# A DiT block in float32: causal attention with its split weights held in SBUF, and the seams between stages rearranged

### What is the reference?

```python
mod = (_silu(c) @ wmod)                      # 4 x (6 * 128): shift, scale, gate, twice
h = _layernorm(x) * (1 + ca) + sa            # x is (4, 1024, 128) float32
x = x + ga * _L0_attn_ref(h, ...)            # 16 heads of 64, causal, relative positions
h = _layernorm(x) * (1 + cb) + sb
x = x + gb * _L0_ffn_ref(h, ...)             # 2 layers: local attention (window 64), layernorm, GEGLU

# _L0_attn_ref
q, k, v = einsum('bsx,xAnh->Abnsh', input, w);  q = q + q_bias
a = einsum('bnqh,bnkh->bnqk', q, k) * h ** -0.5 + relative_causal(pos_scores)
a = softmax(where(mask, a, NEG_INF))
out = einsum('bnqk,bnkh->bqnh', a, v).reshape(b, s, n * h) @ out_kernel + out_bias
```

### What does the change do?

The split weights stay in SBUF: `whl` lives until the end of the attention, the projections read slices of it, and the two writes to HBM and all loads of `wts` and `wv` are gone. The loads of the setup are waited for in three groups, with the position tables first and the weights last. In the first layernorm the adding of the gated bias to X goes chunk by chunk into the loop. In the attention the look-ahead stops at the last head, and the last head's reciprocals are turned by TensorE, spread over 64 partitions by eight matmuls and multiplied in by VectorE. In the second layernorm VectorE writes the odd chunks of Z, and only the first layer's weights are loaded there; those of the second are prepared during the MLP of the first layer.

```diff
 def add_mod_and_weights(nc, m, i):
-            sp.dma_start(w3[:, :, :], i["qkv"].rearrange("x a n h -> x a (n h)")).then_inc(loaded, 16)
-            sp.dma_start(wqT[:, :, :], i["wqT"]).then_inc(loaded, 16)
-            sp.dma_start(posT[:, :, :], i["posT"]).then_inc(loaded, 16)
...
+            sp.dma_start(wqT[:, :, :], i["wqT"]).then_inc(pos_in, 16)
+            sp.dma_start(posT[:, :, :], i["posT"]).then_inc(pos_in, 16)
+            sp.dma_start(cT[:, :], i["cT"]).then_inc(mod_in, 16)
+            sp.dma_start(biasT[0:DH, :], i["biasT"]).then_inc(mod_in, 16)
+            sp.dma_start(wmod[:, :], i["wmod"]).then_inc(mod_in, 16)
+            sp.dma_start(w3[:, :, :], i["qkv"].rearrange("x a n h -> x a (n h)")).then_inc(qkv_in, 16)
...
-            sp.dma_start(parts[0], whl[:, :, 0, :].bitcast(F32)).then_inc(weights_out, 16)
-            sp.wait_ge(lo_ready, 1)
-            sp.dma_start(parts[1], whl[:, :, 1, :].bitcast(F32)).then_inc(weights_out, 16)
-            sp.wait_ge(weights_out, 32)
...
-            pe.wait_ge(loaded, 96)
+            pe.wait_ge(pos_in, 32)
...
-            dve.wait_ge(loaded, 96)
+            dve.wait_ge(mod_in, 48)
+            dve.tensor_scalar(m.bias[0:DH, :], biasT[0:DH, :], 1.0 / QKV_C, None, ALU.mult)
+            dve.wait_ge(qkv_in, 16)
 def add_layernorm(nc, m, name, src, scale, shift, dst, meanwhile=None):
+                elif n % 2 == 1:          # VectorE, normalise(n), dst == "Z"
+                    b, c = n // 2, CH * (n % 2)
+                    dve.wait_ge(norm_ready, n + 1)
+                    for rows, o in ((slice(0, 64), 0), (slice(64, P), 1)):
+                        dve.tensor_scalar(m.Z3[rows, b, c + o:c + o + CH], dev[rows, n, :], scale(n)[rows], shift(n)[rows],
+                                          ALU.mult, ALU.add)
...
                 if n < N:
                     deviation(n)
+                    if meanwhile:
+                        meanwhile["vector"](dve, n)
...
-            if meanwhile:
-                meanwhile["vector"](dve)
...
-                else:                     # ScalarE, finish(n)
+                elif n % 2 == 0:
 def prepare_attention(m, i):
+        def vector(dve, n):
+            x = m.X[:, CH * n:CH * n + CH]
+            dve.tensor_scalar(x, x, a.gate_bias[:, n // 2:n // 2 + 1], None, ALU.add)
 def add_attention(nc, m, i, dinv):
+        def wanted(it, h, u):
+            return it < ITERS - 1 or h == 0 or h < 3 and u < 2
...
-                        wh, wl = (wv[:, k, :, :].rearrange("p s w -> p (s w)") for k in range(2))
+                        wh, wl = (m.whl[:, pair:pair + 2, k, 3 * P:4 * P] for k in range(2))
...
-                    mm = three(bank[:, :], wts[p][:, 0, w, :], wts[p][:, 1, w, :], xh, xl)
+                    mm = three(bank[:, :], m.whl[:, pair, 0, cols], m.whl[:, pair, 1, cols], xh, xl)
...
                         def next_scores(u, s):
+                            if n == HEADS - 1 and u == NP4 - 1:
+                                return
...
             outputs((2, 4), SLOT - 1, 1)
-            pe.wait_ge(ot_ready, HEADS + 3)
+            pe.wait_ge(rcp_ready, HEADS)
+            pe.transpose(sc[1][0:TILES, 0:P], rcp[:, 1, :], m.ident[:, :]).then_inc(rcp_turned, 1)
+            pe.wait_ge(rcp_copied, 1)
+            for t in range(TILES):
+                mm = pe.matmul(sc[0][DH:P, P * t:P * t + P], m.sel[:, t, 0:DH].bitcast(F32), rcp_t[:, :], start=True, stop=True,
+                               skip_group_check=True)
+            mm.then_inc(rcp_spread, 1)
...
+            dve.wait_ge(rcp_turned, 1)
+            dve.tensor_copy(rcp_t[:, :], sc[1][0:TILES, 0:P]).then_inc(rcp_copied, 1)
             add_out(2 * HEADS + 1, slice(1, 3), 1)
+            dve.wait_ge(rcp_spread, 1)
+            dve.wait_ge(out_taken, 2 * HEADS + 2)
+            for c in range(2):
+                x = slice(CH * c, CH * c + CH)
+                dve.tensor_tensor(ot[DH:P, x], oh[DH:P, x], sc[0][DH:P, x], ALU.mult).then_inc(last_ready, 1)
...
-            pool.wait_ge(ot_ready, HEADS + 2)
-            normalise(HEADS - 1, 1)
-def load_layers(m, i):
+def load_layer(m, i, n):
+        def between(act, k):
+            if k == 4:
+                act.wait_ge(loaded, 16 * LOADS)
+                act.activation(w.wh[:, :], w32[:, :], ACT.Copy).then_inc(split_high, 1)
+                act.activation(w.w1h[:, :], w132[:, :], ACT.Copy).then_inc(split_high, 1)
         def gpsimd(pool):
-            pool.wait_ge(loaded, 16 * LOADS * DEPTH)
+            pool.wait_ge(loaded, 16 * LOADS)
...                               # the tables, then wl and w1l, of layer n alone
-def add_mlp(nc, m, layer, out=None):
+def add_mlp(nc, m, layer, out=None, meanwhile=None):
+                if meanwhile:
+                    meanwhile["between"](act, n)
...
+                    add_mlp(nc, m, layer, out if layer == DEPTH - 1 else None,
+                            load_layer(m, i, layer + 1) if layer < DEPTH - 1 else None)
```

More of the change, by code:

```diff
@@ L139, in _ @@
             dve.tensor_tensor(whl[:, :, 1, :], wc[:, :, :, :].rearrange("p q a w -> p q (a w)"),
-                              whl[:, :, 0, :].bitcast(F32), ALU.subtract).then_inc(lo_ready, 1)
-            dve.tensor_scalar(m.bias[0:DH, :], biasT[0:DH, :], 1.0 / QKV_C, None, ALU.mult)
+                              whl[:, :, 0, :].bitcast(F32), ALU.subtract)
             dve.wait_ge(pos_bias, 1)
@@ L248, in normalise @@
                     dve.tensor_scalar(dev[:, n, :], dev[:, n, :], scale(n), shift(n), ALU.mult, ALU.add).then_inc(mod_ready, 1)
+                elif n % 2 == 1:
[4 more added lines that the diff above has]
+                                          ALU.mult, ALU.add)
             if dst == "Z":
                 dve.memset(m.Z3[64:P, :, 0:1], 0.0)
+            if meanwhile:
+                meanwhile["first"](dve)
             for n in range(N + LAG):
@@ L397, in gpsimd, with first @@
             pool.wait_ge(settled, 2)
-        def vector(dve):
+        def first(dve):
             dve.tensor_scalar(a.gate_bias[:, :], m.mod[:, 2, :], m.vecs[:, 0:1], None, ALU.mult).then_inc(gates, 1)
@@ L403, in vector, with add_attention @@
             dve.wait_ge(gates, 1)
[L404 to L408, removed]
+        def vector(dve, n):
+            x = m.X[:, CH * n:CH * n + CH]
+            dve.tensor_scalar(x, x, a.gate_bias[:, n // 2:n // 2 + 1], None, ALU.add)
+        return {"sync": sync, "between": between, "first": first, "vector": vector, "gpsimd": gpsimd}
     return work
-def add_attention(nc, m, i, scratch, dinv):
+def add_attention(nc, m, i, dinv):
     ITERS = PAIRS // 2 * B
@@ L461, in projection, with banked @@
             return ("k", u - 2) if h % 2 == 0 else ("v", 2 * (h // 2) + u - 2)
+        def wanted(it, h, u):
+            return it < ITERS - 1 or h == 0 or h < 3 and u < 2
+        def banked(it, h, u):
+            done = len(FIRST) + NP4 * (SLOT * it + h) + u
+            return done - 2 if it == ITERS - 1 and h >= 2 else done
         def has_product(h, u):
@@ L514, in _ @@
                     for h in range(SLOT):
-                        reciprocals(SLOT * it + h, h % 2)
+                        if SLOT * it + h < HEADS - 1:
+                            reciprocals(SLOT * it + h, h % 2)
                         if (r, h) == (0, 0):
-                            load_wo(0, now)
+                            load_wo(0, group)
                         elif (r, h) == (0, 1):
[L519 to L525, removed]
+                            load_wo(1, group)
             for p in range(2):
-                sp.wait_ge(w_in[p], 16 * (PAIRS // 2 + 1))
                 sp.wait_ge(wo_in[p], 16 * (PAIRS // 2 + p))
-            sp.wait_ge(wv_in, 32 * (PAIRS // 2 + 1))
-            sp.wait_ge(rb_in, 16 * (HEADS + 1))
+            sp.wait_ge(rb_in, 16 * HEADS)
         @block.tensor
@@ L538, in three, with project @@
                 return pe.matmul(out, w_lo, x_hi, start=False, stop=True)
-            def project(bank, what, c, e, p, b):
+            def project(bank, what, c, e, pair, b):
                 chunk = 2 * b + (c if what != "v" else c // 2)
@@ L546, in project @@
                         tokens = slice(P * (2 * (c % 2) + x), P * (2 * (c % 2) + x) + P)
-                        out = bank[:, 2 * P * x:2 * P * x + 2 * P]
-                        wh, wl = (wv[:, k, :, :].rearrange("p s w -> p (s w)") for k in range(2))
+                        out = bank[:, 2 * P * x:2 * P * x + 2 * P].rearrange("p (s w) -> p s w", s=2)
+                        wh, wl = (m.whl[:, pair:pair + 2, k, 3 * P:4 * P] for k in range(2))
                         pe.matmul(out, xh[:, tokens], wh, start=True, stop=False)
@@ L626, in projected @@
                                     pe.wait_ge(kl_ready, 4 * g + 8)
+                                elif it == ITERS - 1 and h == 2:
+                                    pe.wait_ge(qf_ready, 2 * n + 2)
                                 else:
@@ L643, in projected @@
```

(87 more changed lines are left out.)

78 lines of the change are left out of this document (30 added, 48 removed).

### Where does the old version spend its time?

How to read it: one execution, slowest core, us unless ns; L and a number is a source line. 1 busy time by engine, 2 the same in 40 slices (tenths; PEclk the granted TensorE clock), 3 DMA queues, 4 the chain that set the end, 5 groups by cost and what they waited for, 6 DMA issues and landing times. The chain is left out here.

```text
span 2199.5 us, 41188 instructions
## 1 busy us (share of the span) xinstructions
PE 2036.7 (93%) x15377; PEld 1561.4 (71%) x15441; DVE 1570.0 (71%) x2761; ACT 1582.8 (72%) x3975; POOL 841.2 (38%) x623
## 2 busy tenths in 40 slices
PE   5699999999999999999999996599998889999978
PEld 3477777777777777777777772477776457777735
DVE  3666666666666666666666663599996569999947
ACT  2477767676776767677776765699998439999952
POOL 1533333333333333333333332455554115555520
PEclk9799999999999999999999997799999899999989
DMA  5000001100011000011100003011110001111101
GB/s 187 21 13 16 16 16 28 24 17 15 11 20 30 18 16 15 15 23 23 18 16 16 20 22 113 17 33 31 31 30 18 1 15 25 31 31 31 28 1 39
DMA packets 96794, 59.88 MB, mean 27 GB/s; under 512 B 71267, under 2 KB 79885, under 8 KB 96021
## 3 DMA queue, kind: packets, MB, share of 16 engines
q1 hardware_dynamic: 96596, 57.25, 10.9%
HBM read 34.16 MB, written 6.55 MB: 19 GB/s over the span
## 5 line engine op out<-in xcount | busy, mean ns | idle before, releaser
L723 ACT ACTIVATE p32A<-scA,nm 128x896 f32<-128x896 f32 (+3 forms) x257 | 245.3, 954 | 257.3 <-DVE nm L813 256.5
L875 POOL TENSOR_TENSOR qh<-qf,zero 128x512 fp32r<-128x512 f32 x130 | 135.1, 1039 | 583.7 <-DVE qf L785 583.7
L811 DVE TENSOR_TENSOR scA<-scA,nat 128x128 f32<-128x128 f32 x257 | 77.0, 300 | 302.6 <-PE scA L538 302.6
L813 DVE TENSOR_REDUCE nm<-scA 128x1 f32<-128x896 f32 (+3 forms) x257 | 263.3, 1025 | 8.8
L737 ACT ACTIVATE ptA<-turned 128x512 f32<-128x512 f32 (+3 forms) x512 | 245.0, 513 | 14.4 <-PE turned L575 14.0
L575 PE MATMUL turned<-ident,p32A 128*128 128x128 f32 x1664 | 247.8, 278 | 0.0
L1172 ACT ACTIVATE pb_l<-s_ps_l,nm_l,r_l 128x128 f32<-128x128 f32 x512 | 228.5, 468 | 13.2 <-DVE nm_l L1315 11.8
L883 POOL TENSOR_TENSOR ot<-oh,rb 64x1024 f32<-64x1024 f32 x65 | 154.7, 2380 | 215.6 <-DMA rb<-denominators 215.5
L575 PEld LDWEIGHTS turned<-ident,p32A 128*128 128x128 f32 x1664 | 186.5, 140 | 67.8 <-issue 65.3
L587 PE MATMUL po<-ptA,v 128*64 128x256 f32 (+1 forms) x1804 | 230.1, 365 | 0.0
L1360 POOL TENSOR_TENSOR pb_l<-pb_l,rs_l 128x512 f32<-128x512 f32 x128 | 160.3, 1252 | 128.8 <-DVE rs_l L1321 128.8
(11 more groups left out here) (202 smaller groups left out, 5441.8 us busy)
## 6 DMA issues: line engine op xcount, KB each, us to landing
rb<-denominators SPq DMA_DIRECT2D x64, 256.0 KB, 4.0
vs_l<-v_l SPq DMA_DIRECT2D x126, 128.0 KB, 2.3
split_weights<-whl SPq DMA_DIRECT2D x2, 2048.0 KB, 7.0
wts<-split_weights SPq DMA_DIRECT2D x10, 384.0 KB, 4.1
X<-in_xT_dram SPq DMA_DIRECT2D x1, 2048.0 KB
tab_of<-in_rot_dram SPq DMA_DIRECT2D x2, 1024.0 KB
out_dram<-X SPq DMA_DIRECT2D x8, 256.0 KB, 2.0
w<-in_qkv_dram SPq DMA_DIRECT2D x1, 1536.0 KB, 7.4
```

Source lines behind the costliest of these rows:

```text
L723: act.activation(p32[s][u % 2][:, 0:w], sc[s][:, 0:w], ACT.Exp, bias=nm[:, s, u % 2:u % 2 + 1], accum_out=den[:, e, t:t + 1]).then_inc(exp ...
L813: dve.tensor_reduce(nm[:, s, u % 2:u % 2 + 1], sc[s][:, 0:w], AX.X, ALU.max, negate=True).then_inc(mx_ready[s], 1)
```

### What were the times without the change?

| what | us |
|---|---|
| time, median of 3 (2201.33 to 2204.0) | 2202.36 |
| the profiled execution: time, span | 2201.29, 2199.5 |
| TensorE busy in the span (ScalarE 1582.8, VectorE 1570.0, GpSimd 841.2) | 2036.7 |
| TensorE busy between 340 and 1300 us, in the causal attention | 960.00 of 960 |
| the position products of the setup, L110, 16 matmuls in 32 instructions | 7.08 |
| the MLP of the last layer, from 2136 to 2199 us: TensorE busy, ScalarE busy | 56.94, 17.71 |

### What happened to the run time?

The kernel now needs 1.8% less time.

The kernel takes 2162.28 us, median of four runs (2161.23 to 2164.33), against 2202.7 us for the kernel before (now four runs): a ratio of 0.9818, 95% interval 0.9801 to 0.9835, or 40.4 us less. The profiled execution, the slowest of the four, took 2164.33 us with a span of 2162.5 us, so 2.1 us over its median; the one of before lay 1.4 us under its own.

A forecast was written before the change was run, and what follows sets the result against it. TensorE, never idle, was taken to bound the causal attention, so gains lie at seams where one engine or transfer holds all others: 9 + 4.5 + 5 + 5 + 13 - 0.5 = 36 us less, giving 2166 us, 2158 to 2175 in eight of ten.

The forecast's parts named there:

- the loads of weights inside the attention free nothing: Causal attention: TensorE is never idle there (960.00 of 960 us), so taking out its weight loads gains nothing.
- Setup: Before the first layernorm: no second weight write and position products begun about 4 us sooner give 9 us less.
- Start of the attention: First layernorm to attention's first matmul: bias adds in the loop and weights in place give 4.5 us less.
- Last heads: End of attention: stopping the last head's look-ahead projections and scores, about 7 us of TensorE work, gives 5 us less.
- Tail: After the last output: eight small matmuls (3.5 us) and a VectorE multiply start final products at about 1336, 5 us less.
- Second layernorm: One layer split earlier and half of Z on VectorE: it ends near 1378 instead of 1391.4, 13 us less.
- MLP of the first layer: Takes over 2.2 us of ScalarE and 10 us of GpSimd work under TensorE, charged with 0.5 us.
- its way past the upper end: Layernorms: moved adds and splits lengthen them by contention with GpSimd, taking the time past 2175 us.
- The feared side: Projections: strided weight slices slow some 260 of about 0.7 us by a third, costing 60 us, about 2226 us; slower 0.02.

### Why was the prediction right, and where its terms were not?

**The cause.** The gain is not HBM traffic taken out of a kernel bound by TensorE. It is waiting, and some work for heads that never come, taken out at five places where stages meet or end; at four of them one transfer or one engine held all others. In the traces: setup 10.9 us, first layernorm and the attention's wait for its weights 5.8, last heads of the attention 6.0, its tail 7.3, second layernorm 8.9. Four pieces were undone in kernels of their own: the blocking write of the split weights moves the next stage by 5.6 us (the kernel by 4.4), the last head's reciprocals through HBM lengthen the tail by 9.1 us (the kernel 6.2 us slower), the look-ahead past the last head, put back on top of that, moves the next stage by another 4.6 us (the kernel by 5.3), and both layers' weights in the second layernorm lengthen it by 9.0 us (the kernel by 6.2).

**That the loads of weights inside the attention free nothing** was right: with them gone the reciprocals of heads 0 and 60 came 16.8 and 16.9 us earlier, a drift of 0.2 us over 60 heads, and TensorE was never idle there before.

**Setup, 9 us forecast, 10.9 measured.** Right in mechanism, short in size. The step was that the split weights are no longer written to HBM (5 us) and that the matmuls of the position tables begin earlier (4 us). The write alone, put back, costs 5.6 us; the other 5.3 are left for the order of the loads, which was not undone by itself. The position products now begin at 6.8 us instead of 13.1; VectorE's copies begin at 11.4 instead of 13.1 and its last instruction ends 6.4 us earlier.

**Start of the attention, 4.5 us forecast, 5.8 measured.** The wait for the weights from the layernorm's last arithmetic to the first matmul went from 4.7 to 0.8 us. The rest, 1.9 us, is the layernorm with its bias adds inside the loop, where they had stood alone for the last 2.9 us of it. Both parts were read from the two traces and not tried alone. The adds were not free: one of 128 x 512 beside GpSimd's work took 2.52 us, others 0.48.

**Last heads, 5 us forecast, 6.0 measured** (5.7 behind head 60), and 4.6 in the kernel that put the look-ahead back. The step was that of the 7.0 us of TensorE work made for heads that never come, as its matmuls add up, 5 come back as time. Right, in that not all of it does. Where the rest stays is not shown: in the last head TensorE now waits 1.0 and 0.7 us for ScalarE's copies of the turned probabilities, but before it waited 2.1 us there once, and from the reciprocals of head 60 to the last output its busy time fell by 5.5 us and its idle time from 3.5 to 3.3.

**Tail, 5 us forecast, 7.3 measured.** The last head's reciprocals no longer go to HBM and back, but are turned and spread by TensorE. The step that missed is the price of the eight spreading matmuls: 3.5 us behind the last output was forecast, by sixteen like them in the setup, and it was 1.96 us, of which 0.8 lie before that output is whole. So the multiply waits 1.2 us, and the final products start 2.0 us behind the last output instead of 8.7. The way through HBM cost 22.3 us from the last reciprocal to the next stage when it was put back, though the output was whole 6.4 us after that reciprocal.

**Second layernorm, 13 us forecast, 8.9 measured: the term that was mis-sized.** The step was that, with one layer's weights prepared elsewhere, the other's split inside the loop and half of Z written by VectorE, the stage would end about 1.5 us behind the old end of its last normalisation. That the loop itself would grow was put at nothing in the sum. What stands behind the last normalisation did shrink, from 17.2 to 3.6 us, which is 13.6 us. But the loop became 4.7 us longer, from 29.8 to 34.6. Of those, 1.3 us lie in the first matmuls. Stretches of before and of after, to ScalarE's third square (length, busy times, then the granted clock):

```profile
1346.65:1352.96 6.31, 6.23 (x10) 1.61 (x10) 2.12 (x4) 2.50 (x3) 0.00 (x0) 0.77 0.87 305
```

```profile
1316.67:1324.27 7.60, 7.60 (x10) 1.82 (x10) 2.12 (x4) 2.50 (x3) 0.00 (x0) 0.61 0.83 304
```

The same ten matmuls and no GpSimd, but a mean granted clock of 0.61 against 0.77 of 2.4 GHz. That is not the change's as far as the runs show: in the four other kernels with the new tail this stretch took 5.4 to 6.7 us at a granted clock of 1.00 to 0.69, and in the two with the reciprocals through HBM 6.4.

The other 3.4 us come later (23.5 to 27.0), where VectorE and GpSimd meet. With GpSimd's arithmetic left out this part took 24.1 us, and 26.8 to 28.2 in three other kernels that kept it. VectorE's instructions are held there: a subtraction of 2 x 512 takes 3.10 us that started inside a GpSimd subtraction and ended 0.55 us behind it, and 0.68 us alone. The Trainium skill says of this on its page "SBUF — State Buffer", section "Who interferes with whom", that a VectorE instruction with two SBUF inputs contends with a GpSimd instruction that reads SBUF, since its second input comes through a shared interface. The trace agrees: this subtraction has two SBUF inputs, and VectorE's subtractions with one input in PSUM kept to 0.69 us in the same stretch. But GpSimd worked in the loop of the kernel before too, for 10.2 us, and held one such subtraction for 2.51 us. What was new is half of Z on VectorE, and that this saves time was part of the same step and fell. With both layers' weights back and only the sharing of Z kept, this part took 26.1 us against 23.5 before, the stage 47.1 us, as before, and VectorE's pairs of writes to Z took up to 4.38 us beside GpSimd against 1.10 without it. So beside GpSimd the sharing cost the loop about 2.5 us, in one execution of each kernel; with GpSimd's arithmetic out of the loop it was not seen to cost anything. ScalarE's two copies, 2.2 us long, changed this part by 1 us and the stage by nothing.

**MLP of the first layer, 0.5 us charged for preparing the second layer's weights in it.** From its first matmul to the next stage it took 60.55 us with the weights' work and 60.56 without. It is 0.86 us longer than before in both, so the work is hidden, and what the 0.86 us are is not shown.

**The sum.** 36 us were forecast and 40.4 measured between medians, inside the range. It came out near by luck: setup, start, last heads and tail gave 6.5 us more than forecast, the second layernorm 4.1 less, and the stages behind it were 1.9 us longer where 0.5 were charged. The prediction named contention with GpSimd in the layernorms as its way past the upper end; it came, and the other seams outweighed it. It also gave "faster" a chance of 0.96: the kernel is 1.8% faster, clear of the interval, but its own 36 us are only 1.6%, so whoever asks for 2% could not have expected that much from this sum. The feared side, slower projections from strided slices, did not come: a v projection's matmul of 256 columns took 0.28 us from the slices and from the packed tile.

**Open.** The profiled executions differ by 37.0 us and the medians by 40.4. The 1.9 us that the stages behind the second layernorm are longer are not the change's for all that the runs show: the local attention and layernorm of the first layer, the same code in all eight kernels, took 338.2 to 343.9 us. The two shortest (338.2 and 339.9) had a granted clock of 0.96 and 0.84 in their first 35 us, the two longest (342.8 and 343.9) 0.72, and those between 0.78 to 0.80. No run fixed the clock, so this is seen together and not tried.

### What carries over to other kernels?

Look for gain where stages meet: compare the last arithmetic of a stage with the first instruction of the next, and undo what stands in between (a write that is waited for, a reload of what SBUF could hold, a look-ahead for work that never comes, weights prepared for a later stage). Moving work off the end of a stage into its loop is not free where GpSimd works beside a chain on VectorE; in the second layernorm the loop grew by 4.7 us, and leaving GpSimd's arithmetic out gave 2.9 of them back. Giving VectorE more work beside GpSimd is not free either: half of Z cost 2.5 us there. Price small matmuls on a short chain from rows whose shape and neighbours are alike: with the setup's rows as a guide they came out at nearly twice their cost.

### What did the runs show of the hardware that was not expected?

- TensorE's stretches at 1.2 GHz fall differently in kernels whose code up to there differs little or not at all. The stretch of the first ten matmuls of the second layernorm, behind the same tail in five kernels, took from 5.4 us at a mean granted clock of 1.00 to 7.6 us at 0.61, and the same local attention 338.2 to 343.9 us. A difference of 1 or 2 us between two traces there cannot be put down to a change.
- One small VectorE subtraction of 1,024 elements can cost 3.10 us beside GpSimd, nearly as much as GpSimd's own of 128 x 1536, 3.41 us; alone it takes 0.68. Two writes of 64 x 512 with one tensor input in SBUF took 4.75 us beside GpSimd and 1.10 alone.
- VectorE's two 128 x 4 operations at the start of the first layernorm, which the change put there, took 2.67 and 2.54 us, overlapping, beside GpSimd's memsets of 1.80 and 0.95 us, and ended within 0.05 us of the second of them; in the trace of before, at the end of that stage, the same two took 0.22 and 0.16 us.
